# The columns of a criss-cross attention kernel: the last convolution slice stored in parts, and each image's q and k fetched in eight pieces

## The chip, the cores and the metric

The kernel runs on one core of one Trainium2 chip. The metric is the device time of one execution in microseconds (us).

## The reference, cut to what matters

`x` is 8 images of 64 x 64 tokens with 256 channels, in float32. One layer is computed:

```python
q = x @ Wq.T + bq;  k = (x @ Wk.T + bk) * scaling;  v = x @ Wv.T + bv      # x layer-normed
lepe = conv5x5_depthwise(v) + blepe
attn_w = softmax(q k^T along the row    + mask_w);  v1  = attn_w @ v       # each image row
attn_h = softmax(q k^T along the column + mask_h);  out = attn_h @ v1      # each image column
x = x + (out + lepe) @ Wo.T + bo
t = x + FFN of the one expert (of 8) that a gate picks for each token      # E=8, F=1024
```

## The kernel before

The kernel has four stages that follow one another: the rows (128 steps), the convolution for `lepe`, the columns (128 steps), and the experts' chunks. The change is in the end of the convolution and in the columns.

**What lies where.** `big` is one SBUF tensor with two halves, `big[:, 0]` and `big[:, 1]`, 64 KB in each of 128 partitions for either half. In the convolution a half holds 64 of the 256 channels of v for all eight images, a slice; the convolution overwrites v with its result. Slices 0 and 2 lie in half 0, slices 1 and 3 in half 1. `store_slice(k)` (L511 to L517) waits until DVE has finished slice k (`conv_done`) and stores it to the DRAM tensor `lepe_rows`, two DMAs of 512 KB for each image, 256 B at a time. Within a half, images 0 to 3 fill the first 32 KB of a partition and images 4 to 7 the last 32 KB.

In the columns the same halves hold q and k: image b uses half b % 2, its q in the first 32 KB (`q_of`) and its k in the last 32 KB (`k_of`). `load_image(b)` (L526 to L530) fetches them with two DMAs of 4 MB. Image 0 needs slice 2 stored, image 1 needs slice 3 stored.

**The order on SP.** SP issues all these DMAs, in program order, on one queue. After slice 2 it fetches image 0, waits for the end of the convolution on TensorE, fetches the first block of v1, stores all of slice 3 (16 DMAs), and enters the columns' steps.

**A step of the columns.** There are 16 steps per image, and step s stages four columns. POOL copies the step's q and k out of `big` one step ahead (`c_q`, `c_k`, L1472); for step 0 of an image it waits until the image's q and k have landed (`qk_load`). TensorE computes scores (`ps_s`, L630) and, a step behind, transposes of the exponentials (L642) and the weighted sum of v1 (`ps_t`, L654), which needs the v1 block `v_in`. DVE adds the mask and takes maxima and normalises. POOL adds `lepe_in` two steps behind (L1480), TensorE transposes and multiplies with Wo three steps behind (L745, L761), DVE adds the residual `x_r` (`x_st`, L1225, `x2_ready`), and the gate's logits go out five steps behind (`lg_st`, L1072). DVE writes `x_st` of step q in its own step q + 3.

In each step `by_columns` on SP issues, in this order: `x_r` two steps behind (L557), `lepe_in` one step behind (two DMAs, L568), at step 3 of an image the next image's q and k (L528), then the store of `x_st` three steps behind (two DMAs, L583, behind a wait for `x2_ready`), the logits five steps behind (two small DMAs, L589), and the v1 block of the next step (L534). `x_r`, `lepe_in`, `v_in`, `x_st` and `lg_st` have two buffers each, so what is issued late holds up an engine one or two steps later. From step 13 of image 1 on, POOL also scatters two columns of tokens per step to a table (L1426), and from image 1 on DVE routes the tokens of the image before in steps 6 to 12.

Of the kernel before, what the change touches and what calls it, by code (L numbers as in the profile page):

```python
# [29 lines left out]
STEPS = 16  # L30
LAST = IMAGES * STEPS

SLICES = 4
# [3 lines left out]
T_RING = 4  # L37
RUN = 8
RUNS = 3


class Step:
# [44 lines left out]
def need(eng, sem, count):  # L87

    if not isinstance(count, int) or count > 0:
        eng.wait_ge(sem, count)  # L90
# [30 lines left out]
def metaformer_kernel(nc, x, mask_h, mask_w, wqT, bq, wkT, bk, wvT, bv, bands, blepe, woT, bo,  # L121
                      gate_w, gate_b, w1, b1, w2, b2, out):
    IMGS, H, W, C = x.shape
    E, _, F = w1.shape
    TOK = IMGS * H * W
    IMG_TOK = H * W
    KC = C // P
# [16 lines left out]
    PAIRS_A_SLICE = SLICE // 2  # L144
# [8 lines left out]
    q_t = nc.dram_tensor("q_cols", [KC, P, TOK], F32).ap()  # L153
    k_t = nc.dram_tensor("k_cols", [KC, P, TOK], F32).ap()
# [10 lines left out]
    with ExitStack() as ctx:  # L165
# [3 lines left out]
        def sem(name):  # L169
            return ctx.enter_context(nc.semaphore(name))  # L170
# [36 lines left out]
        with ExitStack() as attention:  # L207
# [40 lines left out]
            with ExitStack() as conv_only:  # L248
                band = conv_only.enter_context(nc.sbuf_tensor("band", [P, T_RING, GROUP, BLOCKS * P], F32))

                v_run = conv_only.enter_context(nc.sbuf_tensor("v_run", [P, RUNS, RUN, SPOTS], F32))
                bl_sb = conv_only.enter_context(nc.sbuf_tensor("bl_sb", [P, C], F32))
# [49 lines left out]
        q_of = [big[:, n].rearrange("p n c -> p (n c)")[:, 0:KC * IMG_TOK] for n in range(2)]  # L302
        k_of = [big[:, n].rearrange("p n c -> p (n c)")[:, KC * IMG_TOK:2 * KC * IMG_TOK] for n in range(2)]
# [25 lines left out]
        run_ready, conv_ready, conv_done = sem("run_ready"), sem("conv_ready"), sem("conv_done")  # L329
        lepe_stored = [sem(f"lepe_stored{n}") for n in range(SLICES)]  # L330
        lepe_first = [sem(f"lepe_first{n}") for n in range(SLICES)]
        v_back = sem("v_back")

        qk_load = [sem(f"qk_load{n}") for n in range(2)]
# [5 lines left out]
        staged, lepe_added = sem("staged"), sem("lepe_added")  # L340
# [46 lines left out]
        def token_rows(dram, q):  # L387

            return dram[bass.ds(q.index * ST, ST), :].rearrange("(t p) c -> p t c", p=P)
# [21 lines left out]
        def _(sp):  # L411
# [94 lines left out]
                sp.wait_ge(xb_stored[n], 32 * (LAST // 2))  # L506
            sp.dma_start(bl_sb[:, :], blepe.partition_broadcast(P)).then_inc(bl_load, 16)

            def store_slice(k):

                sp.wait_ge(conv_done, PAIRS_A_SLICE * (k + 1))  # L511
                to = lepe_t.rearrange("(b w r e) c -> b e w r c", b=IMGS, w=W, e=2)
                for b in range(IMGS):
                    for h2 in range(2):
                        sp.dma_start(to[b, h2][:, :, SLICE * k:SLICE * k + SLICE],
                                     big[64 * h2:64 * h2 + 64, k % 2, PAIRS * b:PAIRS * b + PAIRS, :]
                                     ).then_inc(lepe_stored[k] if b else lepe_first[k], 16)  # L517

            for k in range(2):
                store_slice(k)  # L520
                sp.wait_ge(lepe_first[k], 16 * 2)
                sp.wait_ge(lepe_stored[k], 16 * 2 * (IMGS - 1))
                sp.dma_start(big[:, k], v_t[k]).then_inc(v_back, 16)
            store_slice(2)

            def load_image(b):  # L526
                for dst, src in ((q_of[b % 2], q_t), (k_of[b % 2], k_t)):
                    sp.dma_start(dst.rearrange("p (c n) -> p c n", c=KC),  # L528
                                 src[:, :, b * IMG_TOK:(b + 1) * IMG_TOK].rearrange("c p n -> p c n")
                                 ).then_inc(qk_load[b % 2], 16)  # L530

            def load_v1(q):
                need(sp, o_ready, LAST + q.index - 1)
# [8 lines left out]
                sp.dma_start(rl[:, :, :], lg_t[i * IMG_TOK:(i + 1) * IMG_TOK, :].rearrange(  # L542
                    "(p t) e -> p t e", t=RT)).then_inc(rl_load, 16)

            sp.wait_ge(lepe_first[2], 16 * 2)
            sp.wait_ge(lepe_stored[2], 16 * 2 * (IMGS - 1))
            load_image(0)
            sp.wait_ge(conv_ready, C // 2)
            load_v1(Step(0, 0))
            store_slice(3)  # L550

            def by_columns(s):
                q = s.plus(-2)
                if q.valid:

                    need(sp, x2_ready, q.index - 1)
                    sp.dma_start(x_r[:, q.par], token_rows(xb_t, q)).then_inc(xr_load[q.par], 16)  # L557
                q = s.plus(-1)
                if q.valid:
                    if q.at(0, 0):  # L560
                        for n in range(SLICES):
                            sp.wait_ge(lepe_first[n], 16 * 2)
                    if q.at(1, 0):
                        for n in range(SLICES):
                            sp.wait_ge(lepe_stored[n], 16 * 2 * (IMGS - 1))
                    need(sp, lepe_added, q.index - 1)
                    for e in range(2):
                        sp.dma_start(lepe_in[64 * e:64 * e + 64, q.par],  # L568
                                     lepe_t[bass.ds(q.index * ST, ST), P * e:P * e + P].rearrange(
                                         "(l h) c -> h l c", h=H)).then_inc(lepe_load[q.par], 16)  # L570
                if s.valid and s.s == 3:
                    if s.b == 0:
                        sp.wait_ge(lepe_stored[3], 16 * 2 * (IMGS - 1))
                        sp.wait_ge(lepe_first[3], 16 * 2)
                    if s.b + 1 < IMGS:

                        need(sp, staged, 2 * STEPS * s.b)
                        load_image(s.b + 1)
                q = s.plus(-3)
                if q.valid:  # L580
                    sp.wait_ge(x2_ready, q.index + 1)
                    for s2 in range(2):
                        sp.dma_start(tokens_cols(out_t, q, s2), x2_st[64 * s2:64 * s2 + 64, q.par]  # L583
                                     ).then_inc(x2_stored[q.par], 16)
                q = s.plus(-5)
                if q.valid:
                    sp.wait_ge(lg_ready, q.index + 1)
                    for s2 in range(2):
                        sp.dma_start(tokens_cols(lg_t, q, s2), lg_st[64 * s2:64 * s2 + 64, q.par]  # L589
                                     ).then_inc(lg_stored[q.par], 16)  # L590
                if s.valid and s.b > 0 and s.s == LOGITS_BACK:
                    load_logits(s.b - 1)
                q = s.plus(1)
                if q.valid:
                    load_v1(q)

            straight_steps(0, 5, by_columns)
            load_logits(IMGS - 1)

# [7 lines left out]
        def _(pe):  # L607
# [107 lines left out]
            for ch in range(C):  # L715
# [5 lines left out]
                if ch % 2 == 0:  # L721
                    need(pe, conv_done, ch // 2 - len(ps_c) + 1)
                bank = ps_c[ch // 2 % len(ps_c)][:, SPOTS * (ch % 2):SPOTS * (ch % 2) + SPOTS].rearrange(
                    "p (b r) -> p b r", b=IMGS)
                v_ch = v_run[:, ch // RUN % RUNS, ch % RUN, :].rearrange("p (b r) -> p b r", b=IMGS)

# [120 lines left out]
        def _(act):  # L847
# [75 lines left out]
            for g in range(C // RUN):  # L923
                k, at = g // runs_a_slice, g % runs_a_slice
                load_bands(2 * g + 1)
                if k >= 2 and at == 0:
                    act.wait_ge(v_back, 16 * (k - 1))

                need(act, conv_ready, (RUN // 2) * (g - RUNS + 1))
                nc.scalar.activation(v_run[:, g % RUNS],  # L930
                                     big[:, k % 2, :, RUN * at:RUN * at + RUN].rearrange("p n c -> p c n"), ACT.Copy
# [446 lines left out]
        def _(pool):  # L1378
# [29 lines left out]
            for top in range(0, rows, RT):  # L1408
                k = min(RT, rows - top)
# [51 lines left out]
            def by_columns(s):  # L1461
                q = s.plus(-4)
                if q.valid:
                    inverse_deviation(q.par, TT, stat2, q.index, 1e-5, eps2, rstd2)
                q = s.plus(1)
                if q.valid:

                    need(pool, qk_load[q.b % 2], 32 * (q.b // 2 + 1))
                    need(pool, s_ready, LAST + q.index - 1)
                    cols = slice(q.s * LINES, q.s * LINES + LINES)  # L1470
                    for dst, src in ((c_q, q_of), (c_k, k_of)):
                        nc.gpsimd.tensor_copy(  # L1472
                            dst[:, q.par].rearrange("p c (w h) -> p c w h", h=H),
                            src[q.b % 2].rearrange("p (c h w) -> p c w h", c=KC, w=W)[:, :, cols, :]
                        ).then_inc(staged, 1)
                q = s.plus(-2)
                if q.valid:
                    need(pool, o_done, LAST + q.index + 1)
                    need(pool, lepe_load[q.par], 32 * (q.turn + 1))
                    nc.gpsimd.tensor_tensor(o2[:, q.par], o2[:, q.par], lepe_in[:, q.par], ALU.add  # L1480
                                            ).then_inc(lepe_added, 1)
                at = s.index - STEPS - SCATTER_FIRST
                if at >= 0:
                    i, first = at // STEPS, at % STEPS * SCATTER_EACH
                    if first == 0:
                        pool.wait_ge(r_slots_ready, i + 1)
                    if first < RT:
                        scatter_tokens(first, min(SCATTER_EACH, RT - first))
                        if first + SCATTER_EACH >= RT:
                            slots_written(i)  # L1490
# [142 lines left out]
```

## Time and profile before

| | us |
|---|---|
| median of 3 runs | 4698.77 |
| lowest, highest run | 4694.22, 4718.18 |
| the profiled execution | 4698.08 |
| its span, first to last instruction | 4696.3 |
| columns, first scores to last | 1610.6 to 2779.6 |

The profiled execution lies within 1 us of the median, 1.8 us of it outside the span. Line numbers are those of the kernel before. In a profile, PE is TensorE, and SPq is SP's queue of DMAs: a time there is that of issuing, not of the transfer.

### The profile page before, as it was taken

The page shows a single profiled execution, that of the slowest core. Times are in us where ns is not written, and L with a number is a line of the kernel's source. Part 1 is how long each engine was busy: PE and PEld are TensorE (multiplying, and loading weights), DVE is VectorE, ACT ScalarE, POOL GpSimd, SP SyncE. Part 2 cuts the span into 40 slices and gives each one's busy share as a digit, 9 for nine tenths or more (in the row PEclk, how much of TensorE's full clock was granted, in tenths as well). Part 3 has the DMA queues.
Part 4 walks back from the last instruction along what each step waited for, and adds up shares of the span by engine and source line. Part 5 has one row for each costly group of instructions (what it writes and reads, how often), then busy time and mean ns, then how long its engine had stood idle before and what let it go on. Part 6 is the DMA issues. An engine that isn't in the chain of part 4 may idle for free.

```text
span 4696.3 us, 140281 instructions
## 1 busy us (share of the span) xinstructions
PE 4097.5 (87%) x55380; PEld 3760.9 (80%) x55380; DVE 3199.8 (68%) x6028; ACT 2600.0 (55%) x6569; POOL 2176.7 (46%) x2266
## 2 busy tenths in 40 slices
PE   7989999899898778778787871999999999999996
PEld 6889888888787677777777871988988898988995
DVE  6778777787433357666766871777777777777775
ACT  5767777777433366666666750444444444444443
POOL 2222222222000044666666875455656565655665
PEclk9999999999898889898888985999999999999998
DMA  6778777777699976655665542123131313122000
GB/s 183 219 210 223 214 207 223 214 220 220 154 240 277 252 214 200 187 170 136 186 194 184 139 111 92 32 107 114 45 113 43 111 45 118 44 107 105 9 1 1
DMA packets 834068, 688.28 MB, mean 147 GB/s; under 512 B 385464, under 2 KB 790352, under 8 KB 825024
## 3 DMA queue, kind: packets, MB, share of 16 engines
q1 hardware_dynamic: 738656, 510.49, 38.3%
q0 software_dynamic: 60000, 127.81, 8.0%
q10 hardware_dynamic: 34816, 41.95, 3.7%
q8 instruction: 385, 6.31, 0.6%
q14 instruction: 211, 1.73, 0.1%
HBM read 637.40 MB, written 292.67 MB: 198 GB/s over the span
## 4 chain that ended last, share of the span: by engine, by line
PE 55%; SPq 12%; DMA 11%; issue 9%; DVE 7%; POOL 5%; ACT 1%; DVEq 0%; POOLq 0%; ACTq 0%
PE ps_t L836 12%; PE ps_s L819 12%; PE ps_p L761 4%; SPq L486 4%; PE ps_s L630 4%; PE ps_t L642 3%; PE ps_p L729 3%; PE ps_p L702 3%; DMA tok_g<-slot_table,slots_of 3%; PE ps_t L654 3%; DMA gate_logits<-lg_st 3%; DMA x_in<-in_x 2%; PE ps_p L690 2%; PE ps_s L729 2%; SPq L492 2%
## 5 line engine op out<-in xcount | busy, mean ns | idle before, releaser
L836 PE MATMUL ps_t<-w2x,h_high 128*128 128x256 f32 x4544 | 852.8, 289 | 32.2 <-DVE h_low L1324 32.2
L836 PEld LDWEIGHTS ps_t<-w2x,h_high 128*128 128x128 f32 x4544 | 725.2, 195 | 44.4 <-DVE h_low L1324 38.1
L836 PE MATMUL ps_t<-w2x,h_low 128*128 128x256 f32 x2272 | 650.6, 286 | 0.0
L979 ACT ACTIVATE h_raw<-ps_s,w1x 128x512 f32<-128x512 f32 x568 | 391.4, 689 | 448.5 <-PE ps_s L819 431.9
L819 PE MATMUL ps_s<-fT_high,w1x 128*128 128x512 f32 x2272 | 618.4, 394 | 4.8 <-issue 1.9
L859 ACT ACTIVATE r_ex<-r_sc,r_max 128x64 f32<-128x64 f32 x2048 | 504.2, 335 | 212.7 <-DVE r_max L1053 212.7
L1324 DVE TENSOR_TENSOR h_low<-h_raw,h_high 128x512 fp32r<-128x512 f32 x568 | 383.1, 687 | 336.3 <-ACT h_high L982 336.3
L1441 POOL TENSOR_TENSOR xb_st<-x_in,bo_sb 128x512 f32<-128x512 f32 x128 | 170.0, 1328 | 774.7 <-DMA x_in<-in_x 774.7
L859 ACT ACTIVATE c_ex<-c_sc,c_max 128x64 f32<-128x64 f32 x2048 | 501.8, 335 | 33.7 <-DVE c_max L1053 32.4
L1518 POOL DMA_INDIRECT xg<-out,tok_g x300 | 316.9, 1056 | 407.8 <-DVE yo L1312 220.4
L819 PEld LDWEIGHTS ps_s<-fT_high,w1x 128*128 128x128 f32 x2272 | 422.4, 188 | 99.4 <-issue 6.4
L836 PEld LDWEIGHTS ps_t<-w2x,h_low 128*128 128x128 f32 x2272 | 443.0, 195 | 0.0
L968 ACT ACTIVATE fT_high<-ps_p 128x512 fp32r<-128x512 f32 x144 | 78.3, 597 | 544.6 <-PE ps_p L801 544.6
L982 ACT ACTIVATE h_high<-h_raw 128x512 fp32r<-128x512 f32 x568 | 359.1, 632 | 18.1
L819 PE MATMUL ps_s<-fT_low,w1x 128*128 128x512 f32 x1136 | 355.7, 394 | 0.0
L1565 POOL DMA_INDIRECT out<-yo,tok_s x284 | 288.6, 1016 | 86.5 <-issue 86.5
L1472 POOL COPY c_q<-big 128x512 f32<-128x512 f32 x128 | 138.6, 1083 | 378.7 <-issue 377.1
L1426 POOL DMA_INDIRECT slot_table<-r_pair,r_slot_i x256 | 259.9, 1015 | 72.4 <-issue 69.7
L761 PE MATMUL ps_p<-wo_sb,oT_sb 128*128 128x256 f32 x1024 | 260.0, 399 | 13.0 <-issue 12.5
L930 ACT ACTIVATE v_run<-big 128x2048 f32<-128x2048 f32 x32 | 119.6, 3739 | 240.9 <-issue 193.8
L819 PEld LDWEIGHTS ps_s<-fT_low,w1x 128*128 128x128 f32 x1136 | 213.4, 188 | 49.2
L1480 POOL TENSOR_TENSOR o<-o,lepe_in 128x512 f32<-128x512 f32 x128 | 162.4, 1269 | 188.9 <-DMA lepe_in<-lepe_rows 146.2
(188 smaller groups left out, 9433.8 us busy)
## 6 DMA issues: line engine op xcount, KB each, us to landing
band<-in_bands ACTq DMA_DIRECT2D x128, 320.0 KB, 6.0
v_rows<-v_st SPq DMA_DIRECT2D x256, 132.0 KB, 2.7
v_in<-v_rows SPq DMA_DIRECT2D x128, 264.0 KB
x_in<-in_x SPq DMA_DIRECT2D x128, 256.0 KB, 4.0
xb_rows<-xb_st SPq DMA_DIRECT2D x256, 128.0 KB, 3.5
q_cols<-r_q SPq DMA_DIRECT2D x128, 256.0 KB, 3.3
k_cols<-r_k SPq DMA_DIRECT2D x128, 256.0 KB, 3.9
lepe_rows<-big SPq DMA_DIRECT2D x64, 512.0 KB, 10.3
```

The costliest lines, as they stand in the source:

```text
L486: sp.dma_start(to, v_st[:, q.quad, :, k // 2, KEY_DIM // 2 * (k % 2):KEY_DIM // 2 * (k % 2 + 1), :] .rearrange("p t d n -> p t (d n)")).th ...
L729: last = nc.tensor.matmul(bank[:, :, to], band[:, g % T_RING, ch % GROUP, P * (BLOCKS - 1 - blk):P * (BLOCKS - blk)], v_ch[:, :, of], star ...
L761: last = nc.tensor.matmul(ps_p[1][:, C * t:C * t + C], oT_sb[:, e, P * t:P * t + P], wo_sb[:, e, :], start=(e == 0), stop=(e == 1))
L819: last = nc.tensor.matmul(ps_s[:, f % 2, :], w1_hl[par][w_][:, c, P * f:P * f + P], x_[:, c, :], start=(k == 0), stop=(k == 3 * KC - 1))
L836: last = nc.tensor.matmul(ps_t[:, C * i:C * i + C], x_[:, f, rows], w2_hl[par][w_][:, f, :], start=(k == 0), stop=(k == 3 * FB - 1))
L859: last = nc.scalar.activation(ex[:, line, :], sc[:, line, :], ACT.Exp, bias=mx[:, line:line + 1])
L979: nc.scalar.activation(h_raw[:, f, :], ps_s[:, f % 2, :], ACT.Relu, bias=b1_sb[par][:, f:f + 1]).then_inc(relu_done, 1)
L982: nc.scalar.activation(h_high[:, f, :], h_raw[:, f, :], ACT.Copy).then_inc(h_high_done, 1)
L1324: nc.vector.tensor_tensor(h_low[:, f, :], h_raw[:, f, :], h_high[:, f, :].bitcast(F32), ALU.subtract).then_inc(h_low_done, 1)
L1426: nc.gpsimd.indirect_dma_start(out=slot_t, out_offset=bass.IndirectOffsetOnAxis(ap=r_slot_i[:, t:t + 1], axis=0), in_=r_pair[:, t, :], in_ ...
L1518: nc.gpsimd.indirect_dma_start(out=xg[n % RING][:, i, :], out_offset=None, in_=out_t, in_offset=bass.IndirectOffsetOnAxis(ap=tok_g[:, n % ...
L1565: nc.gpsimd.indirect_dma_start(out=out_t, out_offset=bass.IndirectOffsetOnAxis(ap=tok_s[:, par, i:i + 1], axis=0), in_=yo[par][:, i, :], i ...
```

## The change

Slice 2 and image 0: q of image 0 is fetched as soon as images 0 to 3 of slice 2 are stored, k as soon as images 4 to 7 are. For that, the semaphore of images 1 to 7 is split in two (`lepe_low` for images 1 to 3, `lepe_stored` for 4 to 7). Slice 3: only image 0 is stored ahead of the columns; images 1 and 2 are stored in step 1 of image 0, 3 and 4 in step 2, 5 and 6 in step 3, and 7 in step 4. q and k of images 1 to 7 are fetched in eight pieces of 512 tokens each (512 KB of q and 512 KB of k, 2 KB at a time), in steps 6 to 13 of image 0, and in steps 2, 3, 5, 6, 8, 9, 11 and 12 of images 1 to 6. POOL's wait counts the pieces.

```diff
+PIECE_STEPS = (2, 3, 5, 6, 8, 9, 11, 12)
+PIECES = len(PIECE_STEPS)
+FIRST_PIECE_STEPS = (6, 7, 8, 9, 10, 11, 12, 13)
...
-            def store_slice(k):
-                sp.wait_ge(conv_done, PAIRS_A_SLICE * (k + 1))
+            def store_slice(k, images):
                 to = lepe_t.rearrange("(b w r e) c -> b e w r c", b=IMGS, w=W, e=2)
-                for b in range(IMGS):
+                for b in images:
+                    stored = lepe_first[k] if b == 0 else lepe_low[k] if b < IMGS // 2 else lepe_stored[k]
                     for h2 in range(2):
...
+            def low_stored(k):
+                sp.wait_ge(lepe_first[k], 16 * 2)
+                sp.wait_ge(lepe_low[k], 16 * 2 * (IMGS // 2 - 1))
+            def high_stored(k):
+                sp.wait_ge(lepe_stored[k], 16 * 2 * (IMGS // 2))
...
-            def load_image(b):
+            def load_image(b, piece, pieces, of=(0, 1)):
+                n = IMG_TOK // pieces
+                for dst, src in [((q_of[b % 2], q_t), (k_of[b % 2], k_t))[i] for i in of]:
+                    sp.dma_start(dst.rearrange("p (c n) -> p c n", c=KC)[:, :, n * piece:n * piece + n],
+                                 src[:, :, b * IMG_TOK + n * piece:b * IMG_TOK + n * piece + n].rearrange(
+                                     "c p n -> p c n")).then_inc(qk_load[b % 2], 16)
...
-            sp.wait_ge(lepe_first[2], 16 * 2)
-            sp.wait_ge(lepe_stored[2], 16 * 2 * (IMGS - 1))
-            load_image(0)
+            low_stored(2)
+            load_image(0, 0, 1, [0])
+            high_stored(2)
+            load_image(0, 0, 1, [1])
             sp.wait_ge(conv_ready, C // 2)
             load_v1(Step(0, 0))
-            store_slice(3)
+            sp.wait_ge(conv_done, PAIRS_A_SLICE * 4)
+            store_slice(3, [0])
...
-                if s.valid and s.s == 3:
-                    if s.b == 0:
-                        sp.wait_ge(lepe_stored[3], 16 * 2 * (IMGS - 1))
-                        sp.wait_ge(lepe_first[3], 16 * 2)
-                    if s.b + 1 < IMGS:
-                        need(sp, staged, 2 * STEPS * s.b)
-                        load_image(s.b + 1)
+                if s.valid and s.b == 0 and 0 < s.s <= 4:
+                    store_slice(3, [2 * s.s - 1, 2 * s.s][:IMGS - 2 * s.s + 1])
+                steps = FIRST_PIECE_STEPS if s.valid and s.b == 0 else PIECE_STEPS
+                if s.valid and s.b + 1 < IMGS and s.s in steps:
+                    if s.b == 0 and s.s == steps[0]:
+                        low_stored(3)
+                        high_stored(3)
+                    need(sp, staged, 2 * STEPS * s.b)
+                    for piece in [n for n in range(PIECES) if steps[n] == s.s]:
+                        load_image(s.b + 1, piece, PIECES)
...
-                    need(pool, qk_load[q.b % 2], 32 * (q.b // 2 + 1))
+                    need(pool, qk_load[q.b % 2], 32 * PIECES * ((q.b + 1) // 2) + (0 if q.b % 2 else 32))
```

## Rows read from the trace of the kernel before

**Rows 1.** Chain that ended last, 1597 to 2820 us: start, us, what.

```profile
by line: PE ps_p L761 15.7%; DMA gate_logits<-lg_st 10.9%; PE ps_s L630 9.1%; PE ps_t L642 8.6%; issue 8.1%; PE ps_t L654 7.5%; PE ps_p L774 5.3%; SPq L515 4.4%; PE ps_p L745 4.2%; PE ps_p L662 3.0%; POOL slot_table L1426 2.4%; DMA v_in<-v_
1945.80 22.32 DMA gate_logits<-lg_st
```

**Rows 2.** SP's timeline at the columns' start: start, us, line, DMA, count.

```profile
1586.36 0.38 SPq L528 DMA_DIRECT2D big<-q_cols  x1
...
1598.11 54.91 SPq L515 DMA_DIRECT2D lepe_rows<-big  x16
1653.07 3.06 SPq L534 DMA_DIRECT2D v_in<-v_rows  x1
```

**Rows 3.** Chain that ended last: slice 3's third and last stores on SP.

```profile
1609.37 2.75 SPq L515
...
1649.94 3.08 SPq L515
```

**Rows 4.** TensorE's timeline at the columns' start: weighted sums of steps 0, 1, 5.

```profile
1622.33 1.93 PE L654 MATMUL ps_t<-v_in,c_exT 64*64 64x33 f32 x64 [1.16 <-issue]
...
1659.39 1.94 PE L654 MATMUL ps_t<-v_in,c_exT 64*64 64x33 f32 x64 [31.32 <-DMA v_in<-v_rows]
...
1699.94 1.21 PE L654 MATMUL ps_t<-v_in,c_exT 64*64 64x33 f32 x64
```

**Rows 5.** DVE's timeline, x_st of images 0, 1 and 6; brackets: idle, releaser.

```profile
1699.35 0.69 DVE L1225 TENSOR_TENSOR x_st<-ps_p,x_r 128x512 f32<-128x512 f32 x1 [1.64 <-PE ps_p L761]
...
1792.84 0.69 DVE L1225 TENSOR_TENSOR x_st<-ps_p,x_r 128x512 f32<-128x512 f32 x1 [0.77 <-PE ps_p L761]
1799.49 0.69 DVE L1225 TENSOR_TENSOR x_st<-ps_p,x_r 128x512 f32<-128x512 f32 x1 [0.71 <-PE ps_p L761]
1819.29 0.69 DVE L1225 TENSOR_TENSOR x_st<-ps_p,x_r 128x512 f32<-128x512 f32 x1 [1.41 <-DMA x_r<-xb_rows]
1828.48 0.69 DVE L1225 TENSOR_TENSOR x_st<-ps_p,x_r 128x512 f32<-128x512 f32 x1 [1.92 <-PE ps_p L761]
...
2550.09 0.69 DVE L1225 TENSOR_TENSOR x_st<-ps_p,x_r 128x512 f32<-128x512 f32 x1 [0.72 <-PE ps_p L761]
...
2579.38 0.69 DVE L1225 TENSOR_TENSOR x_st<-ps_p,x_r 128x512 f32<-128x512 f32 x1 [1.89 <-PE ps_p L761]
```

**Rows 6.** Waits, 1692 to 2800 us: total us, times, longest.

```profile
POOL o L1480 <- DMA lepe_in<-lepe_rows: 103.0, 7, 16.2
DVE lg_st L1072 <- DMA gate_logits<-lg_st: 75.2, 6, 13.1
```

**Rows 7.** Stretches: length, PE, PEld, DVE, ACT, POOL busy, then clock, DMA share, GB/s.

```profile
1700.00:1788.00 88.00, 84.17 (x2012) 78.98 (x2012) 69.19 (x151) 72.79 (x236) 51.58 (x62) 0.98 0.56 150
1945.00:1967.00 22.00, 11.42 (x240) 10.15 (x229) 8.96 (x17) 12.74 (x42) 9.14 (x10) 0.90 1.01 407
1968.00:1976.00 8.00, 7.24 (x144) 7.06 (x145) 4.78 (x12) 0.49 (x1) 4.86 (x6) 0.50 0.74 182
1976.00:1990.00 14.00, 14.00 (x321) 13.17 (x320) 10.81 (x26) 11.67 (x39) 12.80 (x15) 0.99 0.58 155
```

**Rows 8.** DMA view, 1691 to 1790 us, then 1945 to 1967 us: SP's queue.

```profile
q1 hardware_dynamic: 23345, 14.90, 56.6%
...
DMA packets 1880, 8.95 MB, mean 407 GB/s; under 512 B 454, under 2 KB 1385, under 8 KB 1385
```

**Rows 9.** SP's waits, 1700 to 1788 us: total us, times, longest.

```profile
SPq L583 <- DVE x_st L1225: 20.0, 13, 3.1
```

**Rows 10.** Timeline of single steps of image 2: SP, then POOL.

```profile
1942.47 0.60 SPq L528 DMA_DIRECT2D big<-q_cols  x1
...
1975.14 1.26 SPq L568 DMA_DIRECT2D lepe_in<-lepe_rows  x2
...
1984.44 1.26 POOL L1480 TENSOR_TENSOR o<-o,lepe_in 128x512 f32<-128x512 f32 x1
```

**Rows 11.** TensorE's timeline in image 0's step with the load of image 1.

```profile
1673.35 0.69 PE L630 MATMUL ps_s<-c_k,c_q 32*64 32x64 f32 x11 [3.65 <-issue]
```

More of the change, by code:

```diff
@@ L331, in metaformer_kernel @@
         lepe_first = [sem(f"lepe_first{n}") for n in range(SLICES)]
+        lepe_low = [sem(f"lepe_low{n}") for n in range(SLICES)]
         v_back = sem("v_back")
@@ L516, in store_slice @@
                                      big[64 * h2:64 * h2 + 64, k % 2, PAIRS * b:PAIRS * b + PAIRS, :]
-                                     ).then_inc(lepe_stored[k] if b else lepe_first[k], 16)
+                                     ).then_inc(stored, 16)
+            def low_stored(k):
[3 more added lines that the diff above has]
+                sp.wait_ge(lepe_stored[k], 16 * 2 * (IMGS // 2))
             for k in range(2):
-                store_slice(k)
-                sp.wait_ge(lepe_first[k], 16 * 2)
-                sp.wait_ge(lepe_stored[k], 16 * 2 * (IMGS - 1))
+                sp.wait_ge(conv_done, PAIRS_A_SLICE * (k + 1))
+                store_slice(k, range(IMGS))
+                low_stored(k)
+                high_stored(k)
                 sp.dma_start(big[:, k], v_t[k]).then_inc(v_back, 16)
-            store_slice(2)
-            def load_image(b):
[L527 to L530, printed above, removed]
+            sp.wait_ge(conv_done, PAIRS_A_SLICE * 3)
+            store_slice(2, range(IMGS))
+            def load_image(b, piece, pieces, of=(0, 1)):
[4 more added lines that the diff above has]
+                                     "c p n -> p c n")).then_inc(qk_load[b % 2], 16)
             def load_v1(q):
@@ L564, in by_columns @@
                         for n in range(SLICES):
-                            sp.wait_ge(lepe_stored[n], 16 * 2 * (IMGS - 1))
+                            low_stored(n)
+                            high_stored(n)
                     need(sp, lepe_added, q.index - 1)
```

## Prediction

> **What bounds the kernel now.** I read the page first: the columns are one of four stages, and the change touches only them and the last 12 us of the convolution. Then the chain of waits over that stretch [rows 1]: most of it is TensorE's own work, but a tenth hangs on one DMA, the gate's logits from `lg_st`, in pieces of 22 us, and 4% on SP issuing slice stores. The logits are 4 KB; what is slow is their place in the queue, behind the 8 MB of the next image.
>
> The beginning: SP needs 54.9 us to issue the 16 stores of slice 3 [rows 2], because a full queue holds it. From the third to the last store there are 14 issues in 43.65 us, 3.12 us each [rows 3]. The v1 block for step 1 is issued only then, and TensorE stands still for 31.3 us between the weighted sums of steps 0 and 1 [rows 4]. The fetch of image 1 follows at once, and the sum of step 5 starts at 1699.94.
>
> The images: DVE's `x_st` is written once per step, so its starts measure the pace. In image 0, 13 steps from 1699.35 to 1792.84 take 7.19 us each. Around the fetch of image 2, two steps take 28.99 us (1799.49 to 1828.48), and around the fetch of image 7 29.29 us [rows 5]. These are the first and the last of six such places, one per image 1 to 6, all between 28.9 and 29.6 us. There POOL waits for `lepe_in` and DVE for room in `lg_st` [rows 6]. Behind the stall TensorE runs at a granted clock of 0.50, the lower of its two levels (1.2 GHz), for 8 us; outside it is at 0.98 to 0.99 [rows 7]. So the second of the two long steps belongs to the stall too.
>
> A usual step is TensorE's: 84.17 of 88 us busy, the DMA engines at 0.56. With POOL's scatter, POOL too is nearly full, 12.80 of 14 us [rows 7].
>
> **The change: the beginning.** It removes none of the slice's bytes. It lets steps 1 to 4 run among them. Before, the stores are through about when the v1 block behind them has landed, 1659.3 [rows 4]; that is two stores, 6.2 us, after the last issue. After, the same queue holds, ahead of the v1 block of step 5, the transfers of the steps between as well: four v1 blocks, four of `lepe_in`, three of `x_r` and two of `x_st`, 13 quarters of a step's traffic. A step's traffic keeps the DMA engines busy for 0.56 x 7.19 = 4.0 us [rows 5, 7], so 13 quarters take 13 us: 1672. Fetching q of image 0 without waiting for the last stores of slice 2 brings perhaps 2 us of this forward; I take 2, with 0 and 6.2 us (two stores) as its bounds. The sum of step 5 then starts near 1670 instead of 1699.94, 30 us earlier. SP's order costs some of it: in steps 1 to 3 the next v1 block is issued behind four stores, and the waits for `x2_ready` and for the first image's slices stand in the same line. I take off 3 us: **27 us gained**. Bounds: if the engines alone set the pace from 1622.3 on, step 5 would be summed at 1622.3 + 5 x 7.2 = 1658, 42 us earlier. If the stores and the steps did not overlap at all, SP's three full steps would each take 12.5 us of stores and 7.2 of step, and step 4 6.2 and 7.2, 72.5 us from 1615.6 (1659.3 less 14 stores): 1688, 12 us earlier.
>
> **The change: images 1 to 6.** The two 4 MB DMAs at step 3 go. If what they delayed lands in time, two steps take 14.4 us instead of 29.0 to 29.3: 14.8 us for each image, six times: **89 us gained**. The fetch of image 1, at step 3 of image 0, is within the beginning's stretch and is counted there.
>
> **The change: the pieces.** Seven images times eight steps, 56 steps, each issue two DMAs of 512 KB more. Three prices:
>
> On SP an issue took 0.60 us [rows 10], so 1.2 us per step. SP waits for `x_st` 20.0 us in 13 steps, 1.5 us each [rows 9]. The pieces stand just ahead of that wait and fit, with 0.3 us to spare. Queued behind them are the stores of `x_st` and logits and the next v1 block, which have a step or more. The next `lepe_in` is tightest: its two issues ended at 1976.4, and POOL's addition used it at 1984.44 [rows 10], 8.0 us later.
>
> On the DMA engines a fetch of 8.39 MB at 407 GB/s [rows 7] takes 20.6 us, a pair of pieces 2.6. But its packets are 16 KB, and the pieces' are 2 KB. In a usual stretch 23345 packets of 638 B on average fill 56.6% of 16 engines in 99 us [rows 8], 38 ns each on one engine; a packet of 16 KB takes 20.6 x 16 / 512 = 0.644 us. A straight line between gives 93 ns for 2 KB, and 3.0 us for a pair (an estimate). With the step's own 4.0 us this is 7.0 of 7.2 us. It just fits; in images 1 to 6 every third step is free of pieces.
>
> For the engines, full DMA engines are not free: in the first image load TensorE waited 3.65 us inside its scores with nothing in the profile to wait for [rows 11], while instructions come over DMA queues too. A piece step fills the engines for most of one step, as that load did for three.
>
> So the lower bound is nothing and the upper 3.65 us a step. I take 0.2 us, near the lower end, since POOL waited for `lepe_in` 7 times only in 1692 to 2800 us [rows 6], and 4.0 + 3.0 us still fit: **11 us lost**. Without that cover each microsecond of a piece step costs 56.
>
> The Trainium skill (DMA: Bandwidth & Descriptors, "Rules for kernel authors" and "Anatomy of one DMA") speaks against such pieces: it wants at least 1 MiB per DMA, and fits 2.0 us plus the bytes at 436 GB/s for one issued from GpSimd. By that a piece takes 3.2 us, a pair 6.4, and the sum would be about 4760 us. This trace disagrees for DMAs queued behind each other: a usual step's eight DMAs, none above 264 KB, take 4.0 us together [rows 5, 7].
>
> At no cost: the split semaphores and POOL's other count, since the last piece is issued at step 12 or 13 and POOL waits at step 15, two steps (14 us) later. If a piece were that late, POOL's copies, and with them the scores, would be. After the stall, what is late next is TensorE itself, and POOL in scatter steps.
>
> **The sum.** 4698.1 (this execution; its span and 1.8 us around it, 0.7 us under the median of 4698.8) - 27 - 89 + 11 = **4593 us**.
>
> **The rivals.** *The pieces take their toll.* Each piece step loses 1 us, by SP (1.2 of its 1.5 us of rest are used) or instructions fetched late. 56 us in place of 11: 4638. For it: the margins of 0.2 and 0.3 us. Against it: the loads have one step of slack, and the third step is free.
>
> *The beginning stays the stores'.* No overlap, 12 us in place of 27: 4608. For it: SP issues in order and is held 3.12 us by each store. Against it: steps 1 to 4 need few bytes.
>
> *Slower.* Place: the piece steps. A 512 KB piece costs what a 512 KB slice store costs, 3.12 us [rows 3], though its packets are larger than those of 256 B. A pair takes 6.2 us, with the step's 4.0 us 10.2 instead of 7.2: 3.0 x 56 = 170 us against 116 gained, 4752. It decides from 116 / 56 = 2.1 us per piece step. Against it: 16 KB packets move 2.4 times as fast [rows 2, 7], and 2 KB should lie nearer to them. The skill's rule above comes to the same end; the eight DMAs of a usual step count against both.
>
> *Better.* Pieces for nothing and the beginning at the engines' pace: 4698 - 42 - 89 = 4567, or a little less if the clock gains.
>
> **How the numbers follow.** The forecast has 0.60, the toll 0.17, the beginning 0.12, slower 0.05, better 0.06. The likeliest is 4593, its own range 4570 to 4615. From 4562 to 4650 are the forecast, the two middle rivals and most of the better one; 4650 is the toll with a poorer beginning. A measurement tells about 0.5% (23 us) from no change: faster by more 0.93, within 0.02 (a toll near 2 us), slower 0.05.
>
> **What would show it.** In the profile after: TensorE's sum of step 1 follows that of step 0 within some 10 us, and that of step 5 starts 25 to 30 us sooner after the first scores. `x_st` keeps 7 to 8 us at steps 4 and 5 of images 1 to 6, with no granted clock of 0.5 behind it, and the waits for `lg_st` and `lepe_in` fall to a few us. In piece steps the DMA share is near 0.95, and SP's wait for `x_st` shrinks to under 0.5 us. Wrong would be: POOL waiting for `lepe_in` or TensorE idle behind nothing in many of the 56 steps, piece steps of 8 us or more, or v1 blocks in steps 1 to 4 each landing a full 18 us after the one before.

## The result, and the profile after

The kernel after takes 4646.4 us (median; 4643.7 to 4655.6), the kernel before 4696.5 us beside it: a ratio of 0.9891, 95% interval 0.9868 to 0.9914. On another chip the same kernel gave 0.9918 (0.9900 to 0.9936). So the change makes the kernel faster by 38 to 51 us, where 105 were forecast. The profiled execution took 4643.69 us, its span is 4642.0 us.

The beginning went about as forecast. SP's timeline at the columns' start after the change:

```profile
1570.90 3.92 SPq L545 DMA_DIRECT2D big<-q_cols  x1
1576.54 0.38 SPq L545 DMA_DIRECT2D big<-k_cols  x1
1588.16 0.36 SPq L551 DMA_DIRECT2D v_in<-v_rows  x1
1589.21 8.21 SPq L521 DMA_DIRECT2D lepe_rows<-big  x2
...
1603.42 10.02 SPq L521 DMA_DIRECT2D lepe_rows<-big  x4
1613.48 3.62 SPq L551 DMA_DIRECT2D v_in<-v_rows  x1
```

and TensorE's, the weighted sums of steps 0, 1, 5 and 6 [rows 4]:

```profile
1610.59 1.93 PE L678 MATMUL ps_t<-v_in,c_exT 64*64 64x33 f32 x64 [1.16 <-issue]
...
1617.49 1.44 PE L678 MATMUL ps_t<-v_in,c_exT 64*64 64x33 f32 x64 [1.16 <-issue]
...
1663.78 1.79 PE L678 MATMUL ps_t<-v_in,c_exT 64*64 64x33 f32 x64 [2.24 <-DMA v_in<-v_rows]
...
1671.83 1.22 PE L678 MATMUL ps_t<-v_in,c_exT 64*64 64x33 f32 x64
```

SP issues 2 stores, then 4 per step. The sum of step 1 follows that of step 0 by 6.9 us, before it was 37.1; the sum of step 4 (not shown) still waited 8.0 us for its v1 block. The stretch is to be measured from SP's first v1 issue (1588.16; 1597.06 before), since the convolution's end lies between 1585 and 1610 us in the fourteen profiles of this study, from one execution to the next. From there to the sum of step 5 it was 102.9 us and is 75.6; to `x_st` of step 3 it was 102.3 and is 76.4.

The stall of the image fetch went too. DVE's `x_st` around steps 4 and 5 of image 1 [rows 5], and then around steps 2 and 3 of image 2:

```profile
1775.47 0.69 DVE L1249 TENSOR_TENSOR x_st<-ps_p,x_r 128x512 f32<-128x512 f32 x1 [0.71 <-PE ps_p L785]
1782.12 0.69 DVE L1249 TENSOR_TENSOR x_st<-ps_p,x_r 128x512 f32<-128x512 f32 x1 [0.70 <-PE ps_p L785]
1792.39 0.69 DVE L1249 TENSOR_TENSOR x_st<-ps_p,x_r 128x512 f32<-128x512 f32 x1 [2.29 <-PE ps_p L785]
...
1902.58 0.69 DVE L1249 TENSOR_TENSOR x_st<-ps_p,x_r 128x512 f32<-128x512 f32 x1 [2.09 <-PE ps_p L785]
1915.32 0.69 DVE L1249 TENSOR_TENSOR x_st<-ps_p,x_r 128x512 f32<-128x512 f32 x1 [2.23 <-PE ps_p L785]
```

The two steps take 16.9 us instead of 29.0. But the other interval, 1902.58 to 1915.32, took 12.7 us, where the same one took 7.2 in the kernel before. The waits of the columns after, 1665 to 2750 us, show what grew (total us, times, longest):

```profile
PE ps_s L654 <- issue: 89.7, 44, 4.8
...
POOL o L1504 <- DMA lepe_in<-lepe_rows: 19.8, 8, 6.0
...
PE ps_p L798 <- DVE lg_st L1096: 1.0, 1, 1.0
```

and two of them in the kernel before, 1692 to 2800 us:

```profile
PE ps_p L774 <- DVE lg_st L1072: 58.0, 6, 10.4
...
PE ps_s L630 <- issue: 37.4, 34, 4.3
```

POOL's wait for `lepe_in` fell from 103.0 to 19.8 us. DVE's wait for room in `lg_st` [rows 6] is no longer among the waits, and that of TensorE's gate product behind it fell from 58.0 to 1.0 us. TensorE's idle time inside the scores, with nothing in the profile to wait for, has more than doubled. The step of 12.7 us from close by, TensorE and SP after:

```profile
1900.74 0.60 SPq L545 DMA_DIRECT2D big<-q_cols  x1
1901.39 0.47 SPq L545 DMA_DIRECT2D big<-k_cols  x1
...
1904.40 0.67 PE L654 MATMUL ps_s<-c_k,c_q 32*64 32x64 f32 x27
1908.87 1.33 PE L654 MATMUL ps_s<-c_k,c_q 32*64 32x64 f32 x37 [3.79 <-issue]
1910.13 1.11 PE L769 MATMUL ps_p<-ident,o 128*128 128x128 f32 x4
```

27 of 64 score matmuls run, TensorE stands for 3.79 us, then the other 37 run. The windows around it (length, PE, PEld, DVE, ACT, POOL busy, granted clock, DMA share, GB/s):

```profile
1896.00:1903.00 7.00, 5.48 (x95) 5.13 (x93) 4.30 (x8) 4.33 (x14) 6.38 (x8) 1.00 0.66 181
1904.00:1908.00 4.00, 1.08 (x59) 0.87 (x50) 1.64 (x6) 1.69 (x8) 3.48 (x5) 0.79 0.80 242
1909.00:1914.00 5.00, 5.00 (x56) 4.83 (x56) 2.71 (x4) 1.60 (x3) 1.90 (x2) 0.58 0.94 308
```

Behind the wait the granted clock falls to 0.58, between the chip's two levels of 1.2 and 2.4 GHz. The interval with this wait of 3.8 us is 5.5 us longer than the same one before; that the lower clock makes up the other 1.7 us is likely, not shown.

### The profile page after: what moved, and what is told of

It is laid out like the page before. It is cut to its first block, busy times and chain, and to the rows that moved or that the text cites. A ratio compares the mean times of both kernels' runs of the same rounds, so it can differ in the third digit from the quotient of the medians.

```text
span 4642.0 us, 140383 instructions
## 1 busy us (share of the span) xinstructions
PE 4102.9 (88%) x55380; PEld 3767.8 (81%) x55380; DVE 3189.7 (69%) x6028; ACT 2600.1 (56%) x6569; POOL 2173.6 (47%) x2266
## 4 chain that ended last, share of the span: by engine, by line
PE 53%; SPq 14%; issue 10%; DMA 9%; DVE 7%; POOL 6%; ACT 1%; DVEq 0%; POOLq 0%; ACTq 0%
PE ps_t L860 12%; PE ps_s L843 12%; SPq L491 4%; PE ps_p L785 4%; PE ps_p L753 3%; DMA tok_g<-slot_table,slots_of 3%; PE ps_s L654 3%; PE ps_t L666 3%; PE ps_t L678 3%; PE ps_p L726 2%; DMA x_in<-in_x 2%; SPq L497 2%; SPq L474 2%; PE ps_s L753 2%; PE ps_t L753 2%
## 5 line engine op out<-in xcount | busy, mean ns | idle before, releaser
L654 PE MATMUL ps_s<-c_k,c_q 32*64 32x64 f32 x8192 | 184.2, 233 | 110.8 <-issue 103.8
L654 PEld LDWEIGHTS ps_s<-c_k,c_q 32*64 32x64 f32 x8192 | 158.7, 142 | 128.1 <-issue 116.6
```

Of the source, the lines that this page charges most:

```text
L654: last = nc.tensor.matmul(ps_s[64 * e:64 * e + 64, i, col:col + 64], q[rows, c, line], k[rows, c, line], start=True, stop=True)
```

## The experiments

Theory F: the pieces keep the DMA engines busy while TensorE needs its next block of instructions, which comes over DMA queues too; TensorE waits and then runs at a lower clock. Rivals: the beginning alone is the gain (B), another cause in images 1 to 6 (S), SP's additional issues (I), late loads behind the pieces (L), the load in whatever step (Q).

The ratio is that of the times to those of the kernel before beside it, with its 95% interval. All stretches below run from one start of `x_st` to another in one profile each: "to step 3" from the first v1 issue, "image 0" from step 3 to 16, "images 1 to 6" from step 16 to 112. The waits are TensorE's idle times put down to nothing, in images 1 to 6, without those in the step where the loop turns. Those at the turn don't follow the pieces: 21.3 us before, 34.9 in the change, 28.1 without pieces, 39.9 with the other steps, 0.5 shifted (there the profile puts what is left down to POOL). A stretch is one execution: the change and the change again differ by 6 us in image 0, 3 us in images 1 to 6 and 5 us in the waits.

| kernel | ratio | to step 3 | image 0 | images 1 to 6 | waits |
|---|---|---|---|---|---|
| before | 1 | 102.3 | 93.5 | 889.6 | 29.6 |
| the change | 0.9891 | 76.4 | 104.3 | 861.5 | 56.5 |
| the change again | 0.9918 | 77.2 | 109.9 | 864.4 | 61.4 |
| whole images | 0.9984 | 76.8 | 116.8 | 907.3 | 36.4 |
| no pieces | 0.9762 | 75.6 | 94.7 | 816.0 | 29.3 |
| half the bytes | 0.9809 | 77.3 | 99.9 | 840.9 | 43.9 |
| behind the stores | 0.9901 | 76.8 | 103.7 | 849.6 | 56.9 |
| other steps | 0.9816 | 77.4 | 111.6 | 825.7 | 37.4 |
| gate between | 0.9884 | 77.1 | 109.6 | 849.6 | 37.3 |
| 16 KB packets | 1.0045 | 77.0 | 130.7 | 923.3 | 87.8 |
| thin | 0.9859 | 77.3 | 105.9 | 852.2 | 52.5 |
| other steps, both | 0.9815 | 75.5 | 102.9 | 824.0 | 34.0 |
| shifted | | 76.5 | 111.6 | 853.9 | 65.9 |
| both, shifted | 0.9788 | 74.0 | 101.6 | 821.9 | 36.5 |

**Whole images.** The changed beginning without the pieces.

```diff
-                steps = FIRST_PIECE_STEPS if s.valid and s.b == 0 else PIECE_STEPS
-                if s.valid and s.b + 1 < IMGS and s.s in steps:
...
+                if s.valid and s.b + 1 < IMGS and s.s == (6 if s.b == 0 else 3):
...
+                    load_image(s.b + 1, 0, 1)
```

> The changed beginning alone: slice 3 in parts as in the change, but q and k of images 1 to 7 again in two DMAs of 4 MB, at step 6 of image 0 and at step 3 of images 1 to 6. Theory F (the pieces' transfers hold up the instructions that TensorE fetches; that toll of about 70 us ate most of what the removed stall gave): the beginning gives its 26 us up to the residual's step 3, the fetch of image 1 then costs a stall of about 15 us of its own, and the six stalls of 29 us for two steps are back: 4670 to 4690 us. Rival B (the pieces are worth nothing, the whole gain is the beginning's): 4640 to 4655.

4704.2 us against 4710.6, 0.9984 (0.9969 to 0.9999). F's 4690 is passed by 14 us, but the kernel before is 12 us slower on this chip too; as ratios, F's range ends at 0.998. The beginning gave its 25 us, but the fetch of image 1 now stalls image 0 (116.8 against 93.5 us, more than the 15 that F gave it), where before it lay in the beginning's own stall. In this profile, 9 us above the median, images 1 to 6 are 18 us longer than before too; no run shows why. B falls: without the pieces almost nothing is gained.

**No pieces.** q and k of images 1 to 7 are not fetched.

```diff
-                    for piece in [n for n in range(PIECES) if steps[n] == s.s]:
-                        load_image(s.b + 1, piece, PIECES)
...
-                    need(pool, qk_load[q.b % 2], 32 * PIECES * ((q.b + 1) // 2) + (0 if q.b % 2 else 32))
+                    need(pool, qk_load[0], 32)
```

> The change without the pieces: q and k of images 1 to 7 are never fetched, images 1 to 7 are computed from what lies in the buffers. It is the floor: what is above it in the change is the price of the pieces. Theory F: some 70 us less than the change, 4565 to 4585, TensorE's idle time ahead of scores with nothing to wait for falls from 90 us to under 45. Rival S (the images 1 to 6 are slow for another reason, the routing and the loop's turn): 4630 or more.

0.9762 (0.9744 to 0.9781): 112 us below the kernel before (by the stretches, 99). In us, 4600.2 lies 15 above F's range, 12 of them this chip's. The two removed stalls together are worth about what the prediction gave them (116); the price of the pieces is the difference to the change, 0.0129 of 4700 us, 61 us, or 1.1 us per piece step on average (by the stretches, 56 us). S falls. Images 1 to 6 whole, the change and then without pieces (columns as above):

```profile
1768.82:2630.27 861.45, 725.53 (x15387) 671.79 (x15386) 605.98 (x1326) 575.39 (x1832) 591.66 (x653) 0.90 0.63 180
1775.03:2591.03 816.00, 704.45 (x15387) 651.37 (x15386) 612.11 (x1326) 574.05 (x1831) 593.37 (x653) 0.93 0.49 130
```

Of the 45.5 us between them, TensorE is busy 21.1 us more at a lower granted clock, its waits put down to nothing, with the turn, are 33.9 us longer (91.3 against 57.4), and its other waits 9.4 us shorter. F's number for the scores, under 45 us, is missed: 56.5 us against 89.7 in 1669 to 2740 us, about half of it at the turn. The waits in the scores do not vanish; they stand at the same places, and most outside the turn are short:

```profile
1770.57 0.80 PE L652 MATMUL ps_s<-c_k,c_q 32*64 32x64 f32 x37 [0.50 <-issue]
1792.55 0.50 PE L652 MATMUL ps_s<-c_k,c_q 32*64 32x64 f32 x18 [1.44 <-issue]
...
1911.47 0.80 PE L652 MATMUL ps_s<-c_k,c_q 32*64 32x64 f32 x37 [0.23 <-issue]
```

1911.47 is the place of the 3.79 us above, in the same step of the same image: 0.23 us.

The single DMA packets of the change's trace show what TensorE waits for. Instructions come on two queues, q8 in blocks of 16 KB and q14 in blocks of 8 KB; TensorE's waits follow those of q8. In 1902.1 to 1906.55 us, from the start of the pair of pieces, 510 of the pair's 512 packets of 2 KB start (1118 less 608 in the first row below) and one of q8; that one starts at 1906.48 and ends at 1907.44, and TensorE goes on at 1908.87. In image 5, where the wait at this place was 0.51 us, no packet of 2 KB starts ahead of the block (2335 to 2339.65 us, the last two rows):

```profile
DMA packets 1119, 1.36 MB, mean 306 GB/s; under 512 B 245, under 2 KB 608, under 8 KB 1118
q8 instruction: 1, 0.02, 1.3%
...
DMA packets 1342, 0.87 MB, mean 186 GB/s; under 512 B 355, under 2 KB 1340, under 8 KB 1340
q8 instruction: 1, 0.02, 1.3%
```

At this place of images 2 to 6, 509, 499, 15, 0 and 492 packets of the pair started ahead of the block, and the waits were 3.79, 3.51, 0.77, 0.51 and 2.69 us; in the change again 509, 6, 501, 234 and 450, and 3.24, 0.77, 3.24, 2.16 and 2.96 us. The block's own transfer is not slower: 1.11 us in the median of images 1 to 6, 1.13 without pieces. It starts later; when it was asked for, no record shows. Elsewhere the link is looser (0.94 us behind 468 packets at a place with 35 matmuls left). In all fourteen profiles, 557 of 586 such waits ahead of the scores and of the transposes of `o` in images 1 to 6 end 1.1 to 1.8 us after the end of a q8 packet; of all moments of those images in the change, 11% lie so.

**Half the bytes.** Half of each piece is not fetched, with the same DMAs.

```diff
-                    sp.dma_start(dst.rearrange("p (c n) -> p c n", c=KC)[:, :, n * piece:n * piece + n],
...
+                    m = n if pieces == 1 else n // 2
+                    sp.dma_start(dst.rearrange("p (c n) -> p c n", c=KC)[:, :, n * piece:n * piece + m],
...
```

> The change with as many piece DMAs, each of half the tokens (256 of 512), so half of q and k of images 1 to 7 is never fetched. Theory F (bytes in the DMA engines): at least half of the toll goes, 4585 to 4615. Rival I (SP's two issues more in a step are the toll): it stays, 4635 to 4650.

0.9809 (0.9790 to 0.9828), 22 us above no pieces, 39 below the change. In us, 4620.7 lies 6 above F's range, on the same chip. As many issues on SP and as many packets (of 1 KB for 2 KB), a third of the price: I falls, the bytes count.

**Behind the stores.** The block of pieces moved behind the stores of residual and logits in `by_columns`.

```diff
+                q = s.plus(-3)
+                if q.valid:
+                    sp.wait_ge(x2_ready, q.index + 1)
...
+                q = s.plus(-5)
+                if q.valid:
+                    sp.wait_ge(lg_ready, q.index + 1)
...
                 steps = FIRST_PIECE_STEPS if s.valid and s.b == 0 else PIECE_STEPS
```

> The change with the pieces issued later in the step: behind the stores of the residual and the logits, ahead of the next v1 block, in place of ahead of the wait for the residual. Same bytes, same DMAs. Theory F: the transfers fall into the part of a step in which TensorE runs few instructions, so fetches are late less: 4605 to 4630. Rival L (late loads in SP's queue are the toll): v1, x_r and lepe_in now stand behind a piece, 4646 to 4680.

0.9901 (0.9874 to 0.9929), as the change. F's number is missed; 4658.0 us lies in L's range. POOL waited 46.0 us for `lepe_in`, 25 times (1690 to 2750 us; 8.0 us, 4 times in the change), and TensorE's waits stayed (56.9 us). The pieces' issue moved by about 4 us against `x_st`; that did not get them out of the waits' way. L's number came, but its cause has no support: with nearly six times the waits for late loads the time was the same.

**Other steps.** TensorE's waits fall into the same seven of the 16 steps in each turn of the loop. The pieces go into others.

```diff
-PIECE_STEPS = (2, 3, 5, 6, 8, 9, 11, 12)
+PIECE_STEPS = (0, 3, 4, 6, 7, 10, 11, 13)
```

> The change with the pieces of images 2 to 7 in steps 0, 3, 4, 6, 7, 10, 11 and 13 in place of 2, 3, 5, 6, 8, 9, 11 and 12. In the traces TensorE waits for its next instructions at the same places of the loop over images 1 to 6 every time (behind the residual of steps 1, 2, 5, 8, 9, 12 and 15), without pieces too; five of the eight piece steps of the change hit one. Theory F (a transfer beside such a place makes that wait long): with none hit, most of the 46 us that images 1 to 6 lose to the pieces comes back: ratio to the kernel before 0.979 to 0.984 (the change 0.989, without pieces 0.976). Rival Q (full DMA engines cost about as much in any step): 0.987 to 0.991.

0.9816 (0.9780 to 0.9852). Images 1 to 6 take 825.7 us, 9.7 above no pieces where the change has 45.5. As many pieces, bytes and issues; only which steps they share has changed. Q falls, in this profile too: between `x_st` of steps 0 and 1 and of steps 4 and 5 the DMA engines were busy at 0.94 and 0.99, and these intervals took 6.7 and 7.0 us in the mean of images 1 to 6, against 6.7 and 7.1 without pieces.

**Gate between.** TensorE's gate product behind the weighted sums.

```diff
-                q = s.plus(-1)
-                if q.valid:
-                    need(pe, v1_load[q.par], 16 * (q.turn + 1))
-                    values(LAST + q.index, c_exT, v1_in[:, q.par])
...
```

The four lines stand ahead of the gate's block instead of behind it.

> The change with TensorE's gate product (8 matmuls, 0.8 us) moved behind the weighted sums in each step of the columns, so that it stands between the sums (64 matmuls in 1.1 us) and the next scores (64 in 1.1 us), the stretch that uses up instructions fastest. Theory F: each wait for instructions in the scores becomes shorter by up to 0.8 us, some 40 of them: 20 to 40 us less than the change, ratio 0.980 to 0.985. Rival N (the wait has another cause than the rate at which instructions are used): no change within 0.3%, 0.987 to 0.991.

0.9884 (0.9853 to 0.9914): no change in time. F's forecast is missed, N's number came. N's cause is not borne out, for the waits did fall, from 56.5 to 37.3 us; but the undisturbed step grew from 6.7 to 6.8 or 6.9 us, which over 96 steps is 10 to 19 us. That this is what took the gain back is likely, not shown.

**16 KB packets.** Pieces by partitions.

```diff
-                n = IMG_TOK // pieces
+                rows = slice(piece, P, pieces)
...
+                    sp.dma_start(dst.rearrange("p (c n) -> p c n", c=KC)[rows],
+                                 src[:, rows, b * IMG_TOK:(b + 1) * IMG_TOK].rearrange("c p n -> p c n")
...
```

> The change with each piece cut by partitions in place of tokens: every eighth partition, all 4096 tokens, so the same number of DMAs and bytes, in packets of 16 KB in place of 2 KB, at the same steps. If the price of the 2 KB packets (3.0 against 2.6 us per pair by the line through two rows) is what counts: a fifth of the toll less, ratio 0.985 to 0.988. Theory F, which counts what stands ahead of an instruction fetch: about the same as the change, 0.987 to 0.991, or worse if a fetch waits behind whole packets.

1.0045 (1.0026 to 1.0064), slower than before, and outside both forecasts but for F's "or worse". The profile is that of the slowest of ten runs (4759 us, the median is 4731). The window of image 0 with pieces, columns as above, in this kernel:

```profile
1692.00:1760.00 68.00, 51.35 (x992) 47.77 (x991) 35.51 (x77) 38.10 (x124) 26.65 (x31) 0.82 1.00 208
```

and after the change:

```profile
1669.00:1735.00 66.00, 58.80 (x1279) 54.59 (x1278) 44.93 (x96) 47.19 (x152) 35.01 (x42) 0.92 0.92 271
```

The engines are full at 208 GB/s. A packet of 16 KB took 1.30 us here in the median, and 0.61 us in the fetch of a whole image over all partitions (1945 to 1967 us, kernel before). So DMAs that take every eighth partition are slow in themselves, and this run doesn't tell what the packet's size alone does. It agrees with F's direction: the busier the engines, the longer TensorE's waits, 87.8 us.

**Thin.** q and k of a piece in steps of their own.

```diff
+THIN = (0, 1, 2, 3, 4, 5, 6, 7, 7, 8, 9, 10, 10, 11, 12, 13)
...
+                    for n in [n for n in range(2 * PIECES) if THIN[n] == s.s]:
+                        load_image(s.b + 1, n // 2, PIECES, [n % 2])
```

> The change with q and k of a piece of images 2 to 7 in steps of their own, so that 16 DMAs of 512 KB lie over steps 0 to 13, one per step and two in steps 7 and 10; image 1 as in the change. Half the bytes per step cost 22 of 60 us where they stood in eight steps. Theory F: twice as many steps at that price, 40 to 45 us, ratio 0.985 to 0.988; if a wait grows faster than the bytes ahead of it, less. Rival I (a price for each DMA issued): as the change, 0.989.

0.9859 (0.9831 to 0.9888), inside F's range; I's 0.989 lies just outside the interval. Below the change it is clear of noise only against its second measurement (0.9918), and it is not clear of the other steps (0.9816).

**The other steps for image 0 too, the change again, and the shift.** The first keeps the other steps for images 1 to 6 and puts image 1's pieces, q and k apart, into steps of image 0 chosen in the same way.

```diff
-FIRST_PIECE_STEPS = (6, 7, 8, 9, 10, 11, 12, 13)
+FIRST_HALF_STEPS = (5, 5, 6, 6, 7, 8, 8, 9, 9, 10, 11, 12, 12, 12, 13, 13)
```

> The run with the pieces of images 2 to 7 in the steps that hit none of the places of waiting, and image 1's pieces, in image 0, cut in q and k and laid mostly into steps 5, 6, 8, 9, 12 and 13, with one half-pair each in 7, 10 and 11, where TensorE waits in image 0. Theory F: up to 10 of the 18 us that image 0 still loses come back: ratio 0.978 to 0.983. Rival Q (full DMA engines cost the same in any step, in image 0 too): 0.981 to 0.985, and image 0 as long as in the run before, 150 us.

0.9815 (0.9800 to 0.9830). Image 0 takes 102.9 us, 8.7 less than with its pieces in steps 6 to 13 in the run before. It makes no difference in the timed ratio, which lies in both ranges; against Q speaks only this one profile.

> The change as it is, beside the other two on the same chip: ratio 0.987 to 0.991, so that the run with the other steps is 0.6 to 1.2% below it. If the other steps were only another chip's luck: no more than 0.3% below.

0.9918 (0.9900 to 0.9936), on the same chip 43 us above the run with the other steps: that gain is not a chip's luck. The ratio itself is a little above the range expected (to 0.991). Measured by this ratio, the price of the pieces is 0.0156 of 4700 us (0.9918 less 0.9762), 73 us.

```diff
             pe.wait_ge(conv_done, C // 2)
+            for n in range(16):
+                nc.tensor.transpose(ps_p[3][:, 0:P], ident[:, :], ident[:, :])
```

> The change with 16 transposes more on TensorE just ahead of the columns (32 instructions, about 2 us, written where the gate writes later). Theory F, that the waits are those for blocks of instructions: each place of waiting moves 16 pairs forward in the program order, so that it has 16 matmuls more of the scores behind it: 37 left becomes 53, 18 becomes 34, 35 becomes 51, 20 becomes 36, and the two ahead of the transposes of the residual's input move into the scores. Rival W (the waits belong to the work at that place, a semaphore or a bank): the same counts as before, 37, 18, 35, 20.

One time, 4644.0 us. The places of waiting in it, images 1 and 2:

```profile
1772.52 1.76 PE L654 MATMUL ps_s<-c_k,c_q 32*64 32x64 f32 x53 [2.14 <-issue]
1797.26 0.74 PE L654 MATMUL ps_s<-c_k,c_q 32*64 32x64 f32 x34 [1.04 <-issue]
1829.58 1.46 PE L654 MATMUL ps_s<-c_k,c_q 32*64 32x64 f32 x51 [2.52 <-issue]
1912.40 1.76 PE L654 MATMUL ps_s<-c_k,c_q 32*64 32x64 f32 x53 [1.32 <-issue]
```

The last of these numbers ahead of the brackets is how many of the 64 matmuls run behind the wait: 53, 34, 51 where the change and no pieces have 37, 18, 35. 16 pairs of instructions more ahead of the loop moved every place by 16 pairs, in images 1 to 6 (20 became 36, and the two ahead of the transposes moved into the scores). W falls. The waits belong to the place in the stream of instructions, not to the work there.

**Both, shifted.** "Other steps, both" and the 16 pairs of "shifted" together.

```diff
+            for n in range(16):
+                nc.tensor.transpose(ps_p[3][:, 0:P], ident[:, :], ident[:, :])
...
+FIRST_HALF_STEPS = (5, 5, 6, 6, 7, 8, 8, 9, 9, 10, 11, 12, 12, 12, 13, 13)
```

> The run with other steps for all images' pieces and the 16 transposes of the shifted run together. In the shifted run the places of waiting stayed in the same seven steps (1, 2, 5, 8, 9, 12, 15), so the pieces still miss them, and at the turn of the loop one of two waits was gone: the interval there took 12 to 13 us in place of 15 to 18, five times. Theory F: 15 to 25 us below the run with the other steps (0.9815), ratio 0.976 to 0.979. If the shorter turn was luck or moves a wait elsewhere: 0.980 to 0.983.

4603.8 us against 4706.8, 0.9788 (0.9764 to 0.9812): the lowest ratio of a version that fetches everything, 48 or 61 us below the change (0.9891 or 0.9918), and inside F's range. But the step from 0.9815, 13 us, is not clear of noise. The interval at the turn did become shorter, five times 12.5 to 14.2 us for 15.3 to 17.7 without the shift; images 1 to 6 as a whole are 2 us shorter, since other steps grew.

## Why the prediction was wrong, point by point

**The beginning: right.** 27 us were forecast for the sum of step 5. It came 75.6 us after the first v1 issue instead of 102.9, 27.3 us earlier. To `x_st` of step 3 it was 25.9 us in the change, and 25 to 28 in the twelve other profiles with this beginning. SP's order did cost time, as the 3 us taken off for it supposed: the sum of step 4 waited 8.0 us for its v1 block, which SP issued behind the four stores of step 3.

**Images 1 to 6: right in kind, 15 us high.** 89 us forecast, 73.6 measured without pieces (889.6 to 816.0). The third step behind `x_st` of step 0 still takes 8 to 10 us, since one of TensorE's waits lies in it.

**The pieces: the step that failed is "I take 0.2 us, near the lower end", 11 us lost.** The runs put 61 to 73 us in its place (0.9891 or 0.9918 less 0.9762), 1.1 to 1.3 us per piece step on average. The rival that had it, the toll, gave 1 us and 4638 us, and got a chance of 0.17. Two of the prediction's own signs of being wrong came: TensorE idle behind nothing, and intervals of 8 us and more. The prediction's price on the DMA engines was right: after the change, 1669 to 1735 us, SP's queue shows

```profile
DMA packets 19024, 17.87 MB, mean 271 GB/s; under 512 B 3700, under 2 KB 14913, under 8 KB 19009
...
q1 hardware_dynamic: 19009, 17.66, 90.8%
q8 instruction: 11, 0.18, 1.2%
```

19009 less 14913 are the pieces' 4096 packets of 2 KB; 0.908 x 66 x 16 = 959 us of engine time, less 14913 at 38.4 ns [rows 8], leaves 94 ns for each, and the estimate was 93 (taken singly, they took 87 ns in the median and 103 in the mean). So 4.0 and 3.0 us did fit into the step. What I took from it was wrong: that a transfer which fits costs nothing. I had the row for the wait [rows 11] (in that trace a q8 packet ends at 1671.88, and TensorE goes on at 1673.35), and held waits for loads against it [rows 6], which say nothing on instructions. These stand in the last row above: 11 packets, 0.18 MB, so 16 KB each, counted on the same 16 engines as the pieces. The Trainium skill (Runtime: NRT & Kernel Launch, "Instruction fetch mechanics") has such blocks of 16 KB fetched while the block before them runs, and their cost mostly hidden. The traces agree in part: at the place above the wait was 0.23 us without pieces and 3.79 with them, and even without pieces TensorE's waits in images 1 to 6 add up to 57.4 us, half of it at the turn.

**SP's 0.3 us to spare: no matter.** SP's wait for `x_st` did shrink (1.7 us in all in 1669 to 1725 us [rows 9]), but half the bytes on as many issues cost a third.

**The slower rival: right to be small.** A pair took about 3.0 us of the engines, not 6.2. The fit of the Trainium skill for one DMA issued from GpSimd (DMA: Bandwidth & Descriptors, "Anatomy of one DMA") would give a pair 6.4 us, an estimate; the 94 ns per packet above, of DMAs queued behind each other on SP, disagree.

What stays open: when TensorE's queue asks for a block, which no record shows, why the waits at the turn of the loop vary as they do, and what the packets' size does by itself.

## What to carry to other kernels

A transfer that fits beside an engine's work can still cost time, if that engine's instructions come over the same DMA engines, as they do here: look for idle time put down to nothing, and at which instruction of a loop it stands. Where it stands at the same one in each turn, put background transfers into the other steps; here that gave back 36 of 46 us without a byte less. Where a stall is cut into pieces, price the pieces by the busiest thing they stand beside, not by the free share of the engines' time.

## What the runs showed of the hardware that was not expected

Sixteen more pairs of instructions on TensorE ahead of a loop moved all its waits for instructions by sixteen pairs, and took one of two waits from the turn of the loop. The change at the turn:

```profile
1875.99 0.68 PE L654 MATMUL ps_s<-c_k,c_q 32*64 32x64 f32 x10 [4.47 <-issue]
1879.81 1.76 PE L654 MATMUL ps_s<-c_k,c_q 32*64 32x64 f32 x54 [3.14 <-issue]
```

The shifted kernel there:

```profile
1888.04 1.98 PE L654 MATMUL ps_s<-c_k,c_q 32*64 32x64 f32 x64 [3.84 <-POOL c_k L1498]
```

The `x_st` interval there fell from 15 to 18 us to 12 to 13, five times in an execution. The waits end about 1.4 us after a block of 16 KB has come in on TensorE's instruction queue. And DMAs of 512 KB over every eighth partition kept all engines busy at 208 GB/s, where pieces over all partitions moved 271 at a share of 0.92.
